# New instruction orders for all five engines of a gated cross-attention and mixture-of-experts layer

### What is the reference?

```python
x = x + tanh(g_xattn[0]) * xattn(layernorm(x), ctx, W, b, gamma, beta)
h = layernorm(x)
scores = softmax(h @ gate_w); topk_w, topk_idx = top_k(scores, 2); topk_w /= sum(topk_w)
y = sum over e of w_per_expert[:, e] * ((silu(h @ w_gate[e]) * (h @ w_up[e])) @ w_down[e])
shared = (silu(h @ ws_gate) * (h @ ws_up)) @ ws_down
out = x + tanh(g_ffn[0]) * (y + shared)
```

### What was edited?

The five strings of `PLAN` are replaced; no function is changed, and every engine runs the same set of steps in another order. On PE ten gate steps of the shared expert (S0 to S9) stand ahead of the first turn of a routed pair, where before it was five (S0 to S4); the context projections (`cw`) all come early, and groups 5 to 7 later. In the last third PE's order differs in single places. On SP the loads of y and the stores of the output alternate in another way. The core of the diff:

```diff
     "SP": (
...
-        "ld:26 ld:27 ld:28 ld:29 ld:30 ld:31 ld:32 ld:33 ld:34 ld:35 yl:0 yl:1 yl:2 yl:3 out:0 yl:4 yl:5 "
-        "yl:6 out:1 out:2 yl:7 out:3 out:4 out:5 out:6 out:7"
+        "ld:26 ld:27 ld:28 ld:29 ld:30 ld:31 ld:32 ld:33 ld:34 ld:35 yl:0 yl:1 yl:2 yl:3 out:0 out:1 yl:4 "
+        "out:2 out:3 yl:5 out:4 yl:6 out:5 yl:7 out:6 out:7"
     "POOL": (
-        "px:0 px:1 px:2 px:3 sh:0 sh:1 px:4 px:5 sh:2 px:6 px:7 sh:3 pp:0 sh:4 ph:0 pp:1 pp:2 ph:1 pp:3 "
-        "sh:5 ph:2 sh:6 s0:0 s1:0 s2:0 s3:0 ph:3 pp:4 sh:7 s0:1 s1:1 s2:1 s3:1 ph:4 s0:2 s1:2 s2:2 s3:2 "
-        "s0:3 s1:3 s2:3 s3:3 pp:5 s0:4 s1:4 ph:5 pp:6 ys:0 s2:4 ph:6 pp:7 ys:1 s3:4 ph:7 ys:2 ys:3 ys:4 "
-        "ys:5 s0:5 s1:5 s2:5 s3:5 ys:6 ys:7 ys:8 ys:9 s0:6 s1:6 s2:6 ys:10 s3:6 ys:11 ys:12 s0:7 ys:13 "
-        "ys:14 ys:15 s1:7 ys:16 s2:7 s3:7 ys:17 ys:18 ys:19 ys:20 ys:21 ys:22 ys:23 ys:24 ys:25 ys:26 ys:27 "
+        "px:0 px:1 sh:0 px:2 px:3 sh:1 px:4 px:5 sh:2 sh:3 pp:0 ph:0 pp:1 pp:2 ph:1 px:6 px:7 sh:4 sh:5 "
+        "ph:2 pp:3 s0:0 s1:0 ph:3 s2:0 s3:0 s0:1 pp:4 s1:1 sh:6 ph:4 s2:1 s3:1 s0:2 s1:2 s2:2 s3:2 s0:3 "
+        "s1:3 s2:3 sh:7 pp:5 s3:3 ph:5 s0:4 s1:4 s2:4 pp:6 ys:0 ys:1 s3:4 s0:5 ph:6 s1:5 ys:2 ys:3 s2:5 "
+        "pp:7 s3:5 ys:4 ph:7 ys:5 ys:6 s0:6 ys:7 s1:6 s2:6 ys:8 ys:9 ys:10 s3:6 ys:11 ys:12 ys:13 s0:7 "
+        "ys:14 ys:15 ys:16 s1:7 s2:7 s3:7 ys:17 ys:18 ys:19 ys:20 ys:21 ys:22 ys:23 ys:24 ys:25 ys:26 ys:27 "
...
     "PE": (
-        "tx:0 cw:0 sc:0 tx:1 cw:1 tx:2 sc:1 cw:2 cw:3 tx:3 sc:2 cw:4 ta:0 pj:0 tx:4 sc:3 cw:5 ta:1 sc:4 "
-        "pj:1 ta:2 pj:2 ta:3 th:0 pj:3 tm:0 lg:0 ta:4 ga:S0 th:1 tm:1 rk:0 ga:S1 up:S0 lg:1 tx:5 up:S1 th:2 "
-        "sc:5 tm:2 pj:4 tx:6 rk:1 ga:S2 dn:S0 cnt:0 tx:7 ga:S3 cw:6 lg:2 th:3 up:S2 up:S3 tm:3 dm:S0 lg:3 "
-        "rk:2 ta:5 cnt:1 dn:S1 dm:S1 ga:S4 cw:7 tn:0 tl:0 tn:1 th:4 tl:1 ga:S5 tn:2 tm:4 rk:3 up:S4 dn:S2 "
...
-        "ga:R9 tn:10 dn:S8 up:R8 tl:10 dm:S8 ga:S10 dn:S9 up:R9 tn:11 cnt:3 dm:S9 ga:R10 tm:7 up:S10 dn:R8 "
-        "dm:R8 up:R10 ga:S11 dn:R9 dm:R9 ga:S12 tl:11 up:S11 tn:12 dn:S10 up:S12 tl:12 dm:S10 ga:R11 rk:6 "
...
-        "ga:R25 tn:26 dn:R24 up:R25 tl:26 dm:R24 ga:R26 tn:27 dn:R25 up:R26 tl:27 dm:R25 ga:R27 tn:28 "
-        "dn:R26 up:R27 tl:28 dm:R26 ga:R28 tn:29 dn:R27 up:R28 tl:29 dm:R27 ga:R29 tn:30 dn:R28 up:R29 "
...
+        "tx:0 cw:0 sc:0 cw:1 cw:2 tx:1 cw:3 sc:1 cw:4 ta:0 cw:5 tx:2 pj:0 sc:2 tx:3 cw:6 cw:7 ta:1 sc:3 "
+        "pj:1 ta:2 tx:4 pj:2 sc:4 ta:3 th:0 tm:0 pj:3 lg:0 th:1 ga:S0 tm:1 lg:1 up:S0 rk:0 ga:S1 rk:1 th:2 "
+        "ga:S2 up:S1 dn:S0 dm:S0 tm:2 ga:S3 ta:4 lg:2 up:S2 dn:S1 pj:4 th:3 tm:3 ga:S4 up:S3 lg:3 dm:S1 "
+        "ga:S5 dn:S2 ga:S6 up:S4 dm:S2 rk:2 ga:S7 th:4 rk:3 up:S5 tm:4 cnt:0 ga:S8 tx:5 ga:S9 sc:5 up:S6 "
+        "dn:S3 dm:S3 up:S7 tx:6 lg:4 tn:0 dn:S4 tx:7 up:S8 dm:S4 sc:6 tl:0 dn:S5 dm:S5 ta:5 tn:1 dn:S6 "
...
+        "up:R8 ga:S13 dn:S12 dm:S12 ga:R9 tl:10 up:S13 dn:R7 tn:11 dm:R7 th:7 ga:R10 tl:11 cnt:3 dn:R8 "
+        "dm:R8 up:R9 up:R10 tn:12 dn:S13 dm:S13 tl:12 ga:R11 tn:13 dn:R9 tm:7 dm:R9 ga:R12 dn:R10 tl:13 "
...
+        "tl:25 dm:R23 ga:R25 tn:26 dn:R24 up:R25 tl:26 dm:R24 ga:R26 tn:27 up:R26 tl:27 dn:R25 dm:R25 tn:28 "
+        "ga:R27 tl:28 dn:R26 up:R27 tn:29 dm:R26 ga:R28 tl:29 dn:R27 up:R28 tn:30 dm:R27 ga:R29 tl:30 "
...
```

### What does the profiler show before the change?

How to read it: one execution, slowest core, us unless ns; L and a number is a source line. 1 busy time by engine, 2 the same in 40 slices (tenths; PEclk the granted TensorE clock), 3 DMA queues, 4 the chain that set the end, 5 groups by cost and what they waited for, 6 DMA issues and landing times.

```text
span 272.4 us, 7021 instructions
## 1 busy us (share of the span) xinstructions
PE 207.1 (76%) x2080; PEld 185.6 (68%) x2080; DVE 165.3 (61%) x713; ACT 154.7 (57%) x399; POOL 175.0 (64%) x206
## 2 busy tenths in 40 slices
PE   0267568958777899999999699999999989894000
PEld 0266567737566699998899598898887878783000
DVE  2499999897998688998767456523222222221475
ACT  2058675476967557997878444755555555552000
POOL 3957643467976778888777767777777765565000
PEclk9999995578686899999999889999999999998555
DMA  7994001012013511432221551234424433111897
GB/s 223 405 350 157 1 2 38 5 47 89 31 51 92 152 54 51 109 99 62 76 74 50 152 141 52 79 88 125 124 73 110 117 106 83 39 41 51 310 319 295
DMA packets 25748, 30.80 MB, mean 113 GB/s; under 512 B 4097, under 2 KB 19713, under 8 KB 25329
## 3 DMA queue, kind: packets, MB, share of 16 engines
q1 hardware_dynamic: 20960, 20.03, 24.9%
q0 software_dynamic: 4320, 8.92, 9.8%
q10 hardware_dynamic: 434, 1.41, 1.4%
HBM read 16.17 MB, written 12.08 MB: 104 GB/s over the span
## 4 chain that ended last, share of the span: by engine, by line
PE 50%; DVE 19%; POOL 11%; DMA 8%; issue 7%; ACT 3%; SPq 0%; POOLq 0%
PE y_ps L1063 15%; PE gate_ps L1030 5%; POOL y_tok L502 4%; PE tr_ps L1000 4%; POOL h_rows L495 3%; DMA hT<-y_tok 3%; PE gate_ps L1032 3%; DVE xn L675 3%; PE gate_ps L1031 2%; PE up_ps L1030 2%; PE up_ps L1032 2%; PE up_ps L1031 2%; DVE stats_x L657 2%; PE bank_p L929 2%; DVE x_all L813 2%
## 5 line engine op out<-in xcount | busy, mean ns | idle before, releaser
L502 POOL DMA_INDIRECT y_tok<-y_sb,h_slot x71 | 68.2, 961 | 27.4 <-issue 17.4
L495 POOL DMA_INDIRECT h_rows<-row_sb,pos x64 | 62.3, 974 | 23.0 <-issue 17.7
L854 DVE SCALAR_TENSOR_TENSOR hid<-up_ps,silu 128x512 f32<-128x512 f32 x52 | 35.6, 688 | 56.5 <-PE up_ps L1032 44.9
L1063 PE MATMUL y_ps<-w_down,hid 128*128 (+1 forms) x416 | 64.4, 288 | 1.4 <-DVE hid L854 0.9
L1063 PEld LDWEIGHTS y_ps<-w_down,hid 128*128 128x128 f32 x416 | 54.6, 197 | 4.7 <-issue 3.3
L630 ACT ACTIVATE silu<-gate_ps 128x512 f32<-128x512 f32 x52 | 31.1, 598 | 17.1 <-PE gate_ps L1032 14.9
L638 ACT ACTIVATE y_sb<-y_ps,h_slot 128x128 f32<-128x128 f32 x72 | 22.5, 364 | 14.5 <-PE y_ps L1063 13.4
L1030 PE MATMUL gate_ps<-h_rt,w_hi 128*128 128x128 f16 x144 | 29.4, 221 | 1.0
L1031 PE MATMUL gate_ps<-h_rt,w_hi 128*128 128x128 f16 x144 | 29.1, 219 | 0.0
L1032 PE MATMUL gate_ps<-h_rt,w_lo 128*128 128x128 f16 x144 | 29.1, 219 | 0.0
L1030 PE MATMUL up_ps<-h_rt,w_hi 128*128 128x128 f16 x144 | 26.3, 219 | 0.0
(11 more groups left out here) (145 smaller groups left out, 557.1 us busy)
## 6 DMA issues: line engine op xcount, KB each, us to landing
h_slot<-h_rows SPq DMA_DIRECT2D x72, 65.0 KB, 1.9
x_all<-in_x SPq DMA_DIRECT2D x8, 256.0 KB, 7.9
w_f<-in_w_gu SPq DMA_DIRECT2D x2, 1024.0 KB, 11.6
row_sb<-row_sb SPq DMA_DIRECT2D x8, 256.0 KB, 2.8
w_f<-y_tok SPq DMA_DIRECT2D x4, 512.0 KB, 4.9
out<-x_all SPq DMA_DIRECT2D x8, 256.0 KB, 4.9
hT<-y_tok SPq DMA_DIRECT2D x4, 512.0 KB, 6.9
ctxT<-in_ctx_t ACTq DMA_DIRECT2D x2, 616.0 KB, 6.4
```

Source lines behind the costliest of these rows:

```text
L495: pool.indirect_dma_start(out=h_rows[:, :], out_offset=bass.IndirectOffsetOnAxis(ap=pos[:, g, i, t:t + 1], axis=0), in_=row_sb[:, g % NT, ...
L502: pool.indirect_dma_start(out=y_tok[:, :], out_offset=bass.IndirectOffsetOnAxis(ap=h_slot[:, q % NH, i, TAIL_I:TAIL_I + 1], axis=0), in_=y ...
L854: dve.scalar_tensor_tensor(out=hid[:, u % NS, :], in0=up_ps[u % 2][:, :], scalar=GU_SCALE, in1=silu[:, u % NS, :], op0=ALU.mult, op1=ALU.m ...
L1063: ins = pe.matmul(y_ps[:, cols(i)], hid[:, u % NS, at:at + P], w, start=c == 0, stop=c == 1)
```

### How long did it take before?

| what | before |
|---|---|
| time, median of 3 runs (range) | 275.51 us (274.79 to 276.12) |
| the profiled execution: its time, its span | 274.25 us, 272.4 us |
| PE busy, mean granted clock | 207.1 us (76%), 0.897 |
| POOL busy | 175.0 us (64%) |
| DVE busy | 165.3 us (61%) |
| ACT busy | 154.7 us (57%) |
| chain that ended last | PE 50%, DVE 19%, POOL 11%, DMA 8% |

### Faster or slower?

The kernel now needs 0.53% more time.

| what | before | after |
|---|---|---|
| time, median (range) of 20 runs each | 275.32 us (272.95 to 276.6) | 276.79 us (275.34 to 281.1) |
| ratio to before | 1 | 1.0053, 95% interval 1.0028 to 1.0079 |
| the profiled execution: its time, its span | 274.25 us, 272.4 us | 277.74 us, 276.0 us |
| first load of y issued | 252.06 us | 250.84 us |
| from there to the end of the span | 20.34 us | 25.16 us |

The kernel became slower by 0.53%, 1.5 us. (Slow executions, such as four of the twenty after, at 279.8 to 281.1 us with a lower granted clock, are left out of every ratio, and each ratio is to executions of the kernel before taken beside it.) The two profiled executions differ by more than the medians; they serve for stretches, not for the sum.

A forecast was written before the change was run, and what follows sets the result against it. The prediction took POOL's scatters to cap the gain ahead of the last store of y, and loads waiting for outputs to lengthen the end: 275.5 - 1.5 + 3 = 277.0 us, 8 times in 10 between 272.5 and 280.5 us.

The forecast's parts named there:

- a loss of 3 us at the end: Behind the last store of y: late loads wait for outputs, so the eighth lands at 271.6 to 272 us against 268.46.
- a gain of 1.5 us ahead of it: Ahead of the last store of y: PE waits less, gaining 1.5 us of the 5.6 us that POOL has spare.
- The mechanism at the end: After the last store of y: the first of the last four loads waits for the second output, the last for the sixth.
- its path: At the end: fifth load 259.3 us, combined 265; sixth load 262, combined 267.5; eighth load 268, lands 271.6 to 272.
- The step that failed: Ahead of the last store of y: ten shared units before the first routed one make PE wait less; 1.5 us gained.
- the spacing of turn and subtraction: Near the end of the stretch ahead of the last store of y: this spacing stays about what it was.
- The cap by POOL: Ahead of the end: POOL's scatters, 78% busy of a possible 80% early on, cap the gain at 5.6 us spare.

### Why was the prediction right in its sum and wrong in a step?

The main cause of the measured outcome, 0.53% slower, is SP's order at the end. The new plan puts the fifth to eighth load of y behind the second, fourth, fifth and sixth output, which wait for DVE's combines; a load that could have run already is issued about 3 us after the one ahead of it. Shown by two runs: the old order of loads and stores put back into the new kernel gave 272.59 us instead of 276.79 us (ratio to the kernel before 0.9906 instead of 1.0053), and the new order alone in the old kernel gave 278.06 us (ratio 1.0127, 1.0056 to 1.0197). The end stretch, from the first load of y on, grew from 20.3 to 25.2 us while the DMA rate fell from 309 to 250 GB/s.

Point by point:

- The forecast was 277.0 us from 275.5 us, a loss of 3 us at the end and a gain of 1.5 us ahead of it. Measured: 276.79 us from 275.32 us. Both terms came out larger: the end cost 3.5 us in the old kernel (interval 1.5 to 5.4 us) and about 4 us in the new one, and what runs ahead of it gained about 2.6 us (0.94%, interval 0.43 to 1.46%, 1.2 to 4.0 us). Both forecasts lie within these intervals, so the times alone refute neither size; but that the sum came out within 0.3 us is luck, as the two differences cancelled.
- The mechanism at the end was right, and its path too: the second half of the loads waits for outputs, and the end runs from the sixth load through its combine and the sixth output to the eighth load. Its size was too small: counted from the issue of the first load, the last combine started 4.8 us later than before (21.2 against 16.4 us), not 3 us. The forecast took 3.6 us from the issue of a load to its combine, the value of the first load before, and up to 4 us for the sixth and the eighth. The four late loads took 4.5 to 4.7 us (257.95 to 262.44, 260.84 to 265.54, 264.38 to 269.12, 267.48 to 272.04 us), each with outputs under way beside it, and two of them, the sixth and the eighth, follow each other in the chain that ends last. The Trainium skill, page "DMA: Bandwidth & Descriptors", section "Anatomy of one DMA — SWDGE (gpsimd) path", states that a DMA's wait for a semaphore happens on the issuing sequencer before it is dispatched. By that rule a load that is free to run stands still behind a store that waits for DVE, and the trace agrees: the load at 264.38 us was issued behind the output at 264.00 us, though the buffer it fills was free since PE's last up matmuls, before 246 us, and the data had been there since 250.84 us, when the first load was issued.
- The step that failed is the ground given for the gain ahead of the end. The forecast said that PE would wait less because ten shared units come early, and it expected nothing from the order of the last pairs, as the spacing of turn and subtraction there was about what it was. The gain was found in those pairs instead, all of it or all but some part below 1.2 us. With all new orders, but the old ones of PE and ACT in the last twelve pairs and the old order of loads and stores at the end, the kernel took the same time as before (ratio 1.0002, 0.996 to 1.0043); with the old orders and only PE's and ACT's last twelve pairs new, it took 0.9934 (0.9892 to 0.9977). The distance from a pair's turn to the subtraction in the same bank is indeed unchanged, 1.40 us before and 1.36 us after. The forecast missed another distance, from the subtraction to the gate matmuls of the same pair: one half of a down projection before, and a down half, the up matmuls, the next turn and another down half after. Before, PE's gate weights waited about 0.27 us each time for ACT's copy of the remainder, 3.0 us over eleven pairs, and after 0.5 us; from DVE's product of silu and up matmuls for pair 24 to that for pair 35 it took 36.8 us before and 34.6 us after. The wait is not the whole account: 2.1 us of it come back as waits ahead of the down projection, and the twelve gate matmuls of a pair, 0.96 us behind a wait, take 0.67 us without one. Why they are faster stays open.
- The cap by POOL was not what limited the gain. POOL scatters without a pause in both kernels, which the forecast took for a limit. With 35 of 71 scatters of y left out (half of the routed result missing) the new orders, with the old order of loads and stores at the end, took 271.74 us instead of 272.59 us, less than the runs can tell apart, and POOL waited 46.5 us for ACT where it had waited 4 us at most. On the old orders the same omission gained 0.5%, 1.4 us. Engines whose paces match look like a limit each; taking work away from one shows whether it is the one that holds.
- The higher granted clock after (0.86 and 0.91 from 30 to 90 us, 0.76 and 0.73 before) and the shared units done early bought no time that the runs can show: with them, and without the new last pairs and the new end, the kernel took what it took before, to within 1.2 us. The trace shows where the lead goes: up to 90 us PE has 38 matmul records more than before (447 against 409), from 90 to 120 us 53 fewer (264 against 317), with the clock at 1.00 in both. Which wait costs it that was not tried by a run of its own.

### What carries over to other kernels?

In an in-order DMA queue, put a load whose buffer is already free ahead of every store that still waits for an engine; if the stretch is bound by transfers, look whether the rate over it falls, since the same bytes at a lower rate are gaps. When a tile passes through the same bank twice, count the work between the last pass and its first reader as well as between the two passes, for each period of the steady stretch. And an engine that scatters without a pause and leads the chain of waits may still only keep step: take half of its work away before calling it the limit.

### What did the runs show of the hardware that was not expected?

- In the chain of the kernel after, which is followed back from the last instruction, POOL held 31% of the span, from 112 to 200 us with only two pauses of about 1 us. Still, with half of the scatters of y left out, it took only 0.8 us less from the first scatter of rows to the first load of y (189.6 against 190.3 us, both with the old end).
- The wait of the gate weights for ACT's copy is booked as "issue" in the trace, 0.26 to 0.3 us each, not as a wait for ACT. That it is this wait is read from the times, not from the label: the copy ends at 220.78 us and the weights load at 220.90 us. It goes with the order of the last pairs: eleven such waits with the old order, two with the new, and ten when the old order of these pairs is put back into the new kernel.
- After such a wait the twelve gate matmuls of a pair ran slower than without it: from the first of them to the turn behind them 0.96 us (220.91 to 221.87 us) before; without a wait, from the first gate matmul to the subtraction behind them, 0.67 us (221.73 to 222.40 us) after, at the same granted clock of 1.00. With the old order of the last pairs put back into the new kernel they took 0.94 us or more in ten of eleven pairs; with the new order of these pairs in the old kernel, in two of eleven. What slows them is not shown.
